# A three-layer attention and expert-merged FFN kernel: another order of the first step and of the norms, and transposes of the identity in TensorE's waits

## The edit

- First step: ScalarE makes the six bias passes of the later images (g, theta, phi for each half), the sync engine's DMA copies the stacks (`copy_stacks(0)`, ahead of its loads of images), and the scores go in plain order.
- Norms: `normal_transposes` waits and transposes tile by tile; two residues of the second norm now come ahead of statistics of the next image on VectorE; one square root on ScalarE comes one step earlier in its loop.
- ScalarE evaluates a square root of a constant at the end of the first softmax.
- `keep_busy(count, bank)` transposes the 128x128 identity `count` times into a PSUM bank that nothing reads at that time. It is called in the first step, in the last two and ahead of the gates, with some added waits ahead of it.

The diff, cut to its core (VectorE's loop over maxima in the first step takes the plain order as well, and reads the projection in banks 0 and 1, not 4 and 5):

```diff
+            copy_stacks(0)
...
-            def first_projection():
-
-                for i in range(2):
-                    half = slice(i * HALF, (i + 1) * HALF)
-                    act.wait_ge(proj_ready, i + 1)
-                    for rows, copy, stack in ((THETA_ROWS, PHI_ROWS, theta_stack), (PHI_ROWS, G_ROWS, phi_stack)):
-                        nc.scalar.activation(stack[rows, half], ps[rows, PROJ0 + i, :], ACT.Identity, bias=bias_tpg[rows, 0:1])
-                        nc.scalar.activation(stack[copy, half], ps[rows, PROJ0 + i, :], ACT.Identity,
-                                             bias=bias_tpg[rows, 0:1]).then_inc(stack_hi, 1)
-                for i in range(2):
-                    nc.scalar.activation(g_t[G_ROWS, i * HALF:(i + 1) * HALF], ps[G_ROWS, PROJ0 + i, :], ACT.Identity,
-                                         bias=bias_tpg[G_ROWS, 0:1]).then_inc(stack_copied, 16)
...
-                    first_projection()
+                    for i in range(2):
+                        projection(n, i)
...
+                    else:
+                        nc.scalar.activation(root_table[:], eps_ln[:], ACT.Sqrt)
...
-                        if one and i == 2:
+                        if one and i == 1:
...
+                    residues(xn_hi, xn_lo, xn2_hi, xn2_lo, 4, b, range(2))
                     if one:
                         statistics(t2, stats1, x1_done, range(2, 4), n)
-                    residues(xn_hi, xn_lo, xn2_hi, xn2_lo, 4, b, range(2))
+                    residues(xn_hi, xn_lo, xn2_hi, xn2_lo, 4, b, range(2, 4))
                     if one:
                         step1(statistics(t2, stats1, x1_done, range(4, TILES), n))
...
+            def normal_transposes(src, ready, transposed, b, free=None):
+
+                for half in range(2):
+                    if free is not None:
+                        pe.wait_ge(free, b * 4 + 2 * half + 2)
+                    for t in range(half * HT, half * HT + HT):
+                        pe.wait_ge(ready, b * TILES + t + 1)
+                        for c in range(CC):
+                            last = tr(ps[:, 4 + 2 * half + c, t % HT * P:(t % HT + 1) * P], src[:, t, c * P:(c + 1) * P], ident[:])
+                            if t % HT == HT - 1:
+                                last.then_inc(transposed, 1)
+
             def hidden_chunk(v, j):
 
                 return v[:, j * P:(j + 1) * P]
+
+            def keep_busy(count, bank=3):
+
+                for i in range(count):
+                    tr(ps[:, bank, 0:P], ident[:], ident[:])
...
-            def scores(n, u, first=False):
-
-                if first:
-                    if u in (0, 4):
-                        pe.wait_ge(stack_lo, 2 + u // 2)
-                    if u == 8:
-                        pe.wait_ge(stack_copied, 32)
-                        g_transposes()
-                elif u == 0:
+            def scores(n, u):
+
+                if u == 0:
                     pe.wait_ge(stack_lo, n * 4 + 4)
                     pe.wait_ge(stack_copied, n * 32 + 32)
                 if u >= 3:
                     pe.wait_ge(max_done, n * 2 * TILES + u - 2)
-                t, half = FIRST_SCORES[u] if first else (u // 2, u % 2)
+                t, half = u // 2, u % 2
                 mm(ps[:, u % 3, :], theta_stack[0:MAXROW, t * P:(t + 1) * P],
                    phi_stack[0:MAXROW, half * HALF:(half + 1) * HALF], start=True, stop=True).then_inc(scores_ready, 1)
...
                     pe.wait_ge(weights_loaded, 16 * SMALL_A)
                     for i in range(2):
                         projection(0, i)
-                if one and two:
+                if one:
+                    if not two:
+                        keep_busy(20, 7)
                     pe.wait_ge(stack_hi, n * 4 + 4)
                 if two:
-                    transposes(xn1, xn1_ready, TILES, xn1_t_ready, range(4, 8), b, free=gh_done)
-                if one and two:
+                    normal_transposes(xn1, xn1_ready, xn1_t_ready, b, free=gh_done)
+                if one:
                     g_transposes()
                 for t in range(TILES):
                     if two:
                         qkv(b, t)
                     if one and 1 <= t <= SCORE_TILES:
                         for u in range(2 * TILES * (t - 1) // SCORE_TILES, 2 * TILES * t // SCORE_TILES):
-                            scores(n, u, first=not two)
+                            if not two:
+                                keep_busy(3 if u else 20, 7)
+                            scores(n, u)
                     if two and HT <= t < TILES - 1:
                         transpose_qk(b, 0, t - HT)
                 if not two:
@@ -1421,6 +1404,8 @@
                 if one:
                     pe.wait_ge(max_split, n + 1)
                     tr(ps[0:STACK, 3, C:C + P], neg_max_split[:], ident[:]).then_inc(max_t_ready, 1)
+                if not two:
+                    keep_busy(11, 0)
                 if two:
                     transpose_qk(b, 0, CHUNKS - 1)
                     for g in range(CHUNKS - 1):
@@ -1453,6 +1438,8 @@
                     pe.wait_ge(wt_lo, 7)
                     pe.wait_ge(w_out_loaded, 16 * 4)
                 else:
+                    pe.wait_ge(x1_done, B * TILES)
+                    keep_busy(14)
                     head_dots(b, 0)
                     base_transposes(0)
                     head_dots_by_token(b, 0)
@@ -1463,6 +1450,8 @@
                     base_transposes(3)
                     head_dots(b, 1)
                     head_dots_by_token(b, 1)
+                    pe.wait_ge(wt2_done, 8)
+                    keep_busy(24)
                 if one:
                     softmax_output(n)
                 if not two:
@@ -1470,6 +1459,8 @@
                     pe.wait_ge(x1_done, 4)
                     for i in range(2):
                         projection(f, i)
+                    pe.wait_ge(x1_done, TILES)
+                    keep_busy(26)
                 if two:
 
                     for c in range(CC):
@@ -1508,7 +1499,12 @@
                     if ahead:
                         for i in range(2):
                             projection(f, i)
-                    transposes(xn2, xn2_ready, TILES, xn2_t_ready, range(4, 8), b)
+                    elif one:
+                        pe.wait_ge(x1_done, B * TILES)
+                        keep_busy(25)
+                    else:
+                        keep_busy(25)
+                    normal_transposes(xn2, xn2_ready, xn2_t_ready, b)
                     for i in range(4):
                         half, hc = i // 2, i % 2
                         pe.wait_ge(xn2_lo, b * 4 + 2 * half + 2)
@@ -1520,6 +1516,7 @@
             run_batches(pe, pe_batches)
 
 
+            keep_busy(12)
             pe.wait_ge(gmean_ready, 1)
             pe.wait_ge(wt2_done, 8)
             for c in range(CC):

```

More of the change, by code:

```diff
@@ L88, in hybrid_kernel @@
         idle_pool = sb("idle_pool", [P, 2])
+        root_table = sb("root_table", [P, 1])
         b1_now = sb("b1_now", [P, 2, FJ])
@@ L270, in by_tile @@
             return banks.rearrange("p k (i g j) -> p (k i) g j", g=CHUNKS, j=32)[:, :, :, 0:4]
-        FIRST_SCORES = [(t, 0) for t in range(HT)] + [(t, 1) for t in range(HT)] + \
-            [(t, half) for t in range(HT, TILES) for half in range(2)]
-        PROJ0 = 4
         QT_BANKS = (4, 6, 7, 4)
@@ L777, in normalize @@
                                             ALU.subtract, ALU.mult).then_inc(normalized, 1)
[L779 to L787, removed]
@@ L789, in g_by_token, with dve_part1_maxima @@
-            def g_by_token(n):
+            def dve_part1_maxima(n):
+                for i in range(4):
+                    half = slice(i // 2 * HALF, (i // 2 + 1) * HALF)
+                    stack, rows, residue = ((theta_stack, THETA_ROWS, slice(2 * FB, 3 * FB)),
+                                            (phi_stack, PHI_ROWS, slice(0, FB)))[i % 2]
+                    dve.wait_ge(stack_hi, n * 4 + i + 1)
+                    nc.vector.scalar_tensor_tensor(out=stack[residue, half], in0=ps[rows, i // 2, :],
+                                                   scalar=bias_tpg[rows, 0:1], in1=stack[rows, half].bitcast(F32),
+                                                   op0=ALU.add, op1=ALU.subtract).then_inc(stack_lo, 1)
@@ L791, in g_by_token @@
                 dve.wait_ge(gt_ready, n + 1)
                 nc.vector.tensor_copy(g_tok[:], ps[:, 3, 0:TILES * FB].rearrange("p (t f) -> p t f", f=FB)).then_inc(g_ready, 1)
[L794 to L800, removed]
-                if first:
[L803 to L806, removed]
-                        if u == 8:
[L808 to L815, removed]
+                for u in range(2 * TILES):
+                    dve.wait_ge(scores_ready, n * 2 * TILES + u + 1)
+                    nc.vector.tensor_reduce(neg_halves[:, u // 2, u % 2:u % 2 + 1], ps[:, u % 3, :], AX.X, ALU.max,
```

(10 more changed lines are left out.)

## What the kernel has to compute

```python
# layer 1: non-local block, per image
theta, phi, g = xf @ W_theta + b_theta, xf @ W_phi + b_phi, xf @ W_g + b_g   # 256 -> 32 each
attn = softmax(einsum('bnf,bmf->bnm', theta, phi), axis=-1)                   # 1024 x 1024
t = x + einsum('bnm,bmf->bnf', attn, g) @ W_out + b_out
# layer 2: flow attention with 8 heads of 32, on the normalized tokens
q, k, v = split(layer_norm(t) @ W_qkv.T); q, k = sigmoid(q), sigmoid(k)
# sums over tokens, sink and source terms, a softmax over tokens, kv = k^T (v * competition), q @ kv
t = t + out @ W_proj.T + b_proj
# layer 3: an FFN whose weights are merged per image by gates
h = layer_norm(t)
gates = (relu(h @ gfc1_w.T + gfc1_b) @ gfc2_w.T + gfc2_b).mean(axis=1)        # 8 experts
W1m, W2m = W1 + gates . tv_W1, W2 + gates . tv_W2                             # and the biases
res = h + relu(h @ W1m.T + b1m) @ W2m.T + b2m
t = t + layer_norm(res) * lng + lnb
```

## The kernel as it stood

| What | Value |
|---|---|
| Time, median of 3 runs (lowest to highest) | 615.71 us (614.32 to 616.99) |
| Profiled execution: its time, its span | 620.68 us, 619.0 us |
| Mean granted TensorE clock in it | 0.956 |
| TensorE busy (its weight loads) | 565.4 us, 91% (433.9 us, 70%) |
| VectorE, ScalarE, GpSimd busy | 69%, 46%, 19% |
| Chain that ended last | PE 82%, DVE 10%, ACT 4%, issue 3%, POOL 1% |

### One profiled run, no edit

One profiled execution on the slowest core, in us unless ns is written; L12 is line 12 of the kernel. 1 busy time (PEld: TensorE's weight loads), 2 busy tenths in 40 slices (PEclk: granted clock), 3 DMA queues, 4 the chain that ended last, 5 costly groups with the idle time before them and its releaser, 6 DMA issues.

```text
span 619.0 us, 9630 instructions
## 1 busy us (share of the span) xinstructions
PE 565.4 (91%) x3386; PEld 433.9 (70%) x3386; DVE 426.5 (69%) x1072; ACT 286.1 (46%) x522; POOL 116.4 (19%) x106
## 2 busy tenths in 40 slices
PE   5787999989989899897987978999999999999994
PEld 3434883868838688476774853446999999999993
DVE  2886666898668886789413652488769778869747
ACT  3365466355563565632654233343444444444441
POOL 3200500006000060000411000002713522532500
PEclk9588799999999999999999887998999999999998
DMA  6501200052000030000782135970011132033001
GB/s 180 209 2 68 86 1 2 4 194 92 0 0 0 35 119 0 1 1 34 204 239 86 55 137 188 375 320 2 1 69 59 45 102 86 16 102 102 11 24 69
DMA packets 18360, 51.32 MB, mean 83 GB/s; under 512 B 2732, under 2 KB 5455, under 8 KB 15256
## 3 DMA queue, kind: packets, MB, share of 16 engines
q1 hardware_dynamic: 17224, 50.67, 23.8%
q10 hardware_dynamic: 1104, 0.23, 0.2%
HBM read 37.53 MB, written 12.58 MB: 81 GB/s over the span
## 4 chain that ended last, share of the span: by engine, by line
PE 82%; DVE 10%; ACT 4%; issue 3%; POOL 1%; DVEq 0%; ACTq 0%; POOLq 0%
PE ps L1252 29%; PE ps L1588 14%; PE ps L1546 5%; PE ps L1504 5%; PE ps L1287 3%; PE ps L1242 3%; PE ps L1479 3%; PE ps L1366 2%; PE ps L1556 2%; PE ps L1309 2%; PE ps L1300 2%; DVE q_t L776 2%; PE ps L1328 1%; PE ps L1357 1%; PE ps L1436 1%
## 5 line engine op out<-in xcount | busy, mean ns | idle before, releaser
L648 ACT ACTIVATE h_hi<-ps,b_now 128x512 fp32r<-128x512 f32 x64 | 44.1, 688 | 82.1 <-PE ps L1252 82.0
L1163 DVE TENSOR_TENSOR h_lo<-h_f,h_hi 128x512 fp32r<-128x512 f32 x64 | 47.7, 745 | 44.6 <-ACT h_f L651 44.6
L1588 PE MATMUL ps<-w_hi,h_hi 128*128 128x256 f32 x256 | 72.3, 282 | 0.5 <-issue 0.5
L1588 PE MATMUL ps<-w_hi,h_lo 128*128 128x256 f32 x256 | 72.4, 283 | 0.0
L1588 PE MATMUL ps<-w_lo,h_hi 128*128 128x256 f32 x256 | 72.4, 283 | 0.0
L461 POOL TENSOR_TENSOR xb<-xc,b_now 128x256 f32<-128x256 f32 x32 | 37.1, 1188 | 144.7 <-DVE xc L1022 144.7
L797 DVE TENSOR_REDUCE neg_halves<-ps 128x1 f32<-128x512 f32 x64 | 40.3, 684 | 22.1 <-PE ps L1287 21.9
L1252 PE MATMUL ps<-xc_hi,w_hi 128*128 128x512 f32 x128 | 51.3, 401 | 0.6 <-DVE idle L1011 0.6
L1588 PEld LDWEIGHTS ps<-w_hi,h_hi 128*128 128x128 f32 x256 | 48.9, 191 | 3.7 <-issue 0.9
L1252 PE MATMUL ps<-xc_lo,w_hi 128*128 128x512 f32 x128 | 51.1, 400 | 0.0
L1588 PEld LDWEIGHTS ps<-w_lo,h_hi 128*128 128x128 f32 x256 | 48.9, 191 | 2.4
(11 more groups left out here) (226 smaller groups left out, 1278.1 us busy)
## 6 DMA issues: line engine op xcount, KB each, us to landing
tv_slots<-in_L_ffn_tv_W_dram SPq DMA_DIRECT2D x13, 1024.0 KB, 8.3
xin<-in_x_dram SPq DMA_DIRECT2D x4, 1024.0 KB, 4.9
t<-in_x_dram SPq DMA_DIRECT2D x4, 1024.0 KB, 6.1
normal_t<-xn_hi SPq DMA_DIRECT2D x8, 512.0 KB, 4.1
normal_t<-xn_lo SPq DMA_DIRECT2D x8, 512.0 KB, 3.8
xc_hi<-normal_t SPq DMA_DIRECT2D x8, 512.0 KB, 5.0
xc_lo<-normal_t SPq DMA_DIRECT2D x8, 512.0 KB, 5.7
out_dram<-res SPq DMA_DIRECT2D x7, 512.0 KB, 3.5
```

The lines of the kernel that those rows point to most:

```text
L648: nc.scalar.activation(h_hi[:, j, :], ps[:, j % 2, :], ACT.Relu, bias=b1_now[:, half, j:j + 1])
L1163: nc.vector.tensor_tensor(h_lo[:, j, :], h_f32[:, j % 2, :], h_hi[:, j, :].bitcast(F32), ALU.subtract).then_inc(h_split, 1)
L1588: last = mm(ps[:, 4 + 2 * half + i // 2, (i % 2) * C:(i % 2 + 1) * C], hs[:, j, tok], ws[:, j, :], start=(j == 0 and k == 0 and i % 2 == 0 ...
```

## Expected

TensorE was taken to bound the kernel, busy 91% of the span, with short VectorE norm waits and the half clock after them where the change acts. Gains of about 16 us less 2 us made 14 us: 602 us, between 595.5 and 609 us.

## Measured

New time over old: 0.9835, so faster.

The changed kernel takes 605.13 us (604.99 to 606.0) beside 616.35 us (614.32 to 617.17) for the kernel before on one chip. The ratio is 0.9835, 95% interval 0.98 to 0.9871: 1.3 to 2.0% faster, 11.2 us between the medians. The profiled executions are 606.0 us after and 620.68 us before, so the two traces differ by 14.8 us of span, more than the medians: the traced execution of before was 4.3 us above its median, that of after 0.9 us.

A forecast was written before the change was run, and what follows sets the result against it.

The forecast's parts named there:

- the opposite: Identity transposes don't hold the clock: 16 scores of about 1.3 us, about 625 us; chance of slower 0.04.
- The clock's places: Full clock gives 3 us at 60-70 us, 1.5 at 290, 2.3 at 340-345, 3 to 4 at 360-380.
- The stream of expert weights: Last batch, behind 360 to 380 us: the weight stream shifts as a whole, so 3 to 4 us come.
- The reordered first step: First score moves from 16.08 to near 20 us; without VectorE's gap in the maxima, a delay of 1 to 2 us.
- The three transposes per score: First step: padding of about 0.43 us just fits beside a maximum of about 0.6 us at full clock.
- The terms behind them: Behind the scores: twelve weight transposes at full clock give 1.3 us, softmax blocks about 1.5 us.
- The table load: The square root's table, loaded early, gives 1.28 us.
- The norms: Transposing by tile and residues ahead of statistics take some 2.5 us from waits of 9.7 and 5.0 us.
- the size of the sum: Whole kernel: gains of about 16 us less 2 us make 14 us.
- the clock terms of the forecast: Full-clock gains: 1.3 and 1.5 us behind the scores, then 3, 1.5, 2.3, and 3 to 4 us.

The follow-up runs named there:

- early padding: Identity transposes before and between the first step's scores and after its maxima; the changed kernel without them took 607.70 us, ratio 0.9883.
- two later sets of runs: Experiments' sets: four variants beside a kernel before of 614.5 us, then old first step and padding alone beside one of 616.31 us.
- late padding: Identity transposes in the last two steps and ahead of the gates (14, 24, 25, 25, 12); the changed kernel without them took 610.59 us, ratio 0.9909.

## Looking back

### Why the prediction was right, and where it missed

**The main cause is TensorE's granted clock, held at its upper level by the transposes of the identity in the long waits.** Taken out of the changed kernel, with its waits left in, they cost 6.0 us: 605.1 us becomes 611.1 us, and the mean granted clock, 0.989 to 0.993 in the four executions with them, is 0.951 to 0.968 in the seven without. These two times come from different sets of runs, but the ratios to the kernel before of each set, 0.9835 and 0.9928, lie apart with their intervals (0.98 to 0.9871, 0.9899 to 0.9957). Put alone into the kernel before, without the 96 around the first scores, they bring 6.9 us (616.3 us becomes 609.4 us in one set of runs, clock 0.957 to 0.977). That is more than half of the 11.2 us measured. Most of the rest is the earlier load of the square root's table, 1.3 us, and the norms, 1.9 us in the traces; the new order of the first step costs a little.

**Do transposes of the identity hold the clock?** The prediction took them to, and named the opposite as the strongest way to a slower kernel, about 625 us. From 15 to 30 us TensorE does little but transposes and scores, and the granted clock is 1.00, its upper level of 2.4 GHz; without the padding it is 0.55 in the same stretch, so half speed for nine tenths of it. The Trainium skill, page "TensorE: Matmul & The Clock Gate", section "Part 4: PE-mode transpose", states that a transpose does not count as a busy TensorE for the clock; by that rule the padding would bring no clock and the kernel would be slower. For the transposes of this kernel, on 32-bit data, the trace disagrees: 222 of them, and 1.00 wherever they fill the wait.

**The clock's places were right.** The forecast was 3 us for 60 to 70 us, 1.5 us near 290 us, 2.3 us for 340 to 345 us, and 3 to 4 us for the stretch behind it. In the traces the way from the first norm to the second norm of image 0 is 72.7 us in the kernel before, 70.0 us with nothing but the padding added, and 70.3 us in the changed kernel. The clock from 290 to 295 us was 0.66 and is 1.00. From the softmax of image 3 to its kv product's copy, the changed kernel gained 2.8 us on the kernel before (its lead grows from 7.7 to 10.6 us), of which 2.5 us are 32 products that took 6.42 us at half clock and now take 3.91 us; from its last norm to the merged biases it gained 4.2 us (10.6 to 14.7 us), 1.1 us of them ahead of the gate means, where the norm's transposes also come earlier. The stream of expert weights did shift as a whole, and it became shorter besides: the 104 products with them took 27.8 us before and 25.0 us after, since some had run at half clock.

**The reordered first step** was forecast to cost 1 to 2 us. Counted from ScalarE's first bias pass, the maxima are joined after 16.7 us in three traces with the old order, after 17.9 us in two with the new order and no early padding, and after 17.6 us in three with it. So the order costs 1.2 us there, and its padding gives 0.3 us back; at the first norm only 0.5 us of the cost is left. The three transposes per score fit as forecast, 0.57 us per turn beside 0.60 us per maximum. VectorE paces the maxima at either clock: they take 9.66 us for 16 with and without the padding. The terms behind them were too large: the twelve weight transposes and the softmax blocks at full clock had been put at 2.8 us, and with the early padding the first norm starts 1.2 us earlier than without it. The weight transposes did take 1.48 us in place of 2.76 us, but the next step then waits for VectorE's joined maxima and not for them: it starts 0.63 us behind these in the changed kernel and 1.58 us in the kernel before, so 0.95 us came of 1.3 us.

**The table load** was forecast at 1.28 us and is worth just that: with the old first step, padding and the root's table loaded early the way from the joined maxima to the first norm is 28.6 us, with the same but the late load (and the old norms, which come only behind) 29.9 us. The Trainium skill, page "ScalarE: Activation LUTs", section "What ACT_TABLE_LOAD costs", gives 1283 ns for the load and about 1380 ns for a drain; the trace shows the first (1283 ns) on the chain, and the next pass starts 0.02 us behind it; no run here shows a cost of the drain.

**The norms** were forecast at 2.5 us. With the old norms put back the kernel took 607.7 us, 2.6 us more, though by ratios (0.988 against 0.9835) the two intervals overlap; in the traces the way from the second norm of image 0 to that of image 3 took 1.9 us more at a full clock.

**The step that missed** is the size of the sum: 14 us were forecast and 11.2 us measured between the medians. The direction and the places of the gain were right. That the time of 602 us came within 3.1 us of 605.1 us is in part luck, since the sum itself was slack: the terms as listed add to 16.4 to 17.4 us and not to 16 us, and less 1 to 2 us for the first step they give 14.4 to 16.4 us.

The terms had been read from a profiled execution of 620.68 us and were taken off a median of 615.71 us. In the traces they held: the two spans differ by 14.8 us, and 620.7 less 14 gives 606.7 us beside a measured profiled run of 606.0 us. Between the traces the removed padding costs 8.3 us, but that trace is the slowest of its seven executions; between the medians it costs 6.0 us, where the clock terms of the forecast add to about 13 us. In return more came without padding than forecast, 6.5 us between the traces and 3.4 us between the medians, where table, norms and order had been put at about 2.3 us in all: the unpadded kernel with the new norms had a clock of 0.963 to 0.968 in six of seven executions, the kernel before 0.951 to 0.963, so with shorter waits less clock seems to be lost even unpadded.

Executions do differ in their clock. Of the 20 executions of the kernel before in the two later sets of runs, those with spans of 611.5 to 612.8 us had a mean clock of 0.959 to 0.963, and those of 616.9 to 619.1 us one of 0.951 to 0.953. But this explains only part of the traced execution's surplus: it had a span of 619.0 us at 0.956, while one of 614.6 us had 0.957. Half of the half-clock time is lost, 0.044 x 619.0 = 27.2 us in the one and 0.043 x 614.6 = 26.4 us in the other, so 0.8 us of the 4.4 us between them.

**What stays open:** where the other 3.6 us of the traced execution of before went; the worth of each part of the padding, since the early one is worth 2.6 us by the medians and 1.5 us by the traces, the late one 5.5 us and 2.7 us, and the two by medians already add to more than the 6.0 us of all padding; and whether the half clock near 46 us, which comes in some executions of the same code and not in others, can be kept out.

### What to carry to other kernels

Where the granted clock drops behind waits of a few microseconds, and TensorE bounds what follows, filling the wait with harmless transposes into a free PSUM bank paid 6 to 7 us of 616 here, and the four executions lay within 1.0 us, where those of the kernel before spread over 7.5 us in three sets. Look in the new trace for the half clock that is left: here the piece near 412 us still costs about 1.7 us (0.70 and 0.95 from 410 to 420 us). Size the padding by the waits in the trace, and where it stands between useful products, by the engine that paces them: 0.57 us beside 0.60 us cost nothing. Take gains that are read from a trace off that trace's own time, and only then set them beside the median; and don't read a difference under about 1 us from two single traces before you have seen how far two executions of the same code lie apart at that place.

### What the runs showed of the hardware

- Transposes with the identity on 32-bit data hold the granted clock at its upper level (15 to 30 us, 1.00 against 0.55 without them).
- A piece of half clock can come in one execution and not in another of the same code. In the window at 45 to 50 us the changed kernel had 0.68, and the kernel without the late padding, the same up to 279 us, had 1.00; 16 products there took 3.31 us and 1.93 us.
- A back-to-back transpose of 128x128 32-bit values takes 0.12 us of TensorE's time at full clock (20 in 2.35 us, 12 in 1.48 us) and 0.23 us at half clock (12 in 2.76 us), though a single one is shown with 272 ns.
